# A decoder layer on one core: the first two tiles' attention scores issued among the last batch's projections

**Profiler page.** One profiled execution on the slowest core, in us unless ns is written; L12 is line 12 of the kernel. 1 busy time (PEld: TensorE's weight loads), 2 busy tenths in 40 slices (PEclk: granted clock), 3 DMA queues, 4 the chain that ended last, 5 costly groups with the idle time before them and its releaser, 6 DMA issues.

```text
span 439.5 us, 7306 instructions
## 1 busy us (share of the span) xinstructions
PE 413.0 (94%) x2156; PEld 332.4 (76%) x2157; DVE 275.8 (63%) x681; ACT 209.2 (48%) x368; POOL 131.0 (30%) x126
## 2 busy tenths in 40 slices
PE   3998999899999998999999999999999999999990
PEld 2786565467677777868878888888888888888880
DVE  4278774668777748654746776655665666566650
ACT  3111433574655554232353775566555655565550
POOL 3032342110100110687850133223322322232232
PEclk9999999999999999999999999999999999999997
DMA  8999430000000045333359233333333333333322
GB/s 237 379 335 297 179 107 1 12 21 12 12 20 12 1 173 210 122 120 135 130 190 290 62 61 54 56 53 52 59 58 49 59 52 56 49 59 53 43 25 24
DMA packets 37274, 43.06 MB, mean 98 GB/s; under 512 B 3329, under 2 KB 30593, under 8 KB 37249
## 3 DMA queue, kind: packets, MB, share of 16 engines
q1 hardware_dynamic: 29952, 33.39, 24.1%
q0 software_dynamic: 7152, 9.34, 12.7%
q10 hardware_dynamic: 144, 0.00, 0.0%
HBM read 26.14 MB, written 16.59 MB: 97 GB/s over the span
## 4 chain that ended last, share of the span: by engine, by line
PE 58%; issue 20%; POOL 10%; DVE 6%; DMA 2%; ACT 2%; POOLq 1%; SPq 0%; DVEq 0%
PE bank L1087 36%; POOL slot_in L452 9%; PE bank L1375 9%; PE bank L1378 4%; PE bank L1362 4%; PE bank L1341 2%; PE bank L1269 2%; PE bank L1094 1%; POOL rs L417 1%; DVE st L683 1%; DMA x<-in_x 1%; DMA slot_in<-rows_all,slot 1%; ACT L579 1%; DVE work L720 0%; DVE work L884 0%
## 5 line engine op out<-in xcount | busy, mean ns | idle before, releaser
L462 POOL DMA_INDIRECT out<-sh_act,index x39 | 60.5, 1552 | 145.9 <-ACT sh_act L632 140.1
L1042 DVE TENSOR_TENSOR down_rest<-ew_down,down_high 128x1024 fp32r<-128x1024 f32 x39 | 47.7, 1226 | 66.8 <-ACT down_high L625 66.8
L1087 PE MATMUL bank<-ew_high,row_high 128*128 x156 | 64.9, 416 | 0.0
L1087 PE MATMUL bank<-ew_high,row_rest 128*128 x156 | 61.6, 395 | 0.0
L1087 PE MATMUL bank<-ew_rest,row_high 128*128 x156 | 61.5, 395 | 0.0
L632 ACT ACTIVATE sh_act<-bank,work 128x256 f32<-128x256 f32 x39 | 18.6, 476 | 71.1 <-DMA out<-sh_act,index 42.9
L417 POOL TENSOR_TENSOR rs<-mv,minus_half 128x1 f32<-128x1 f32 (+1 forms) x24 | 17.9, 747 | 109.1 <-DVE mv L691 109.1
L452 POOL DMA_INDIRECT slot_in<-rows_all,slot x32 | 39.5, 1235 | 26.1 <-DVE rows_all L951 16.7
L625 ACT ACTIVATE down_high<-ew_down 128x1024 fp32r x39 | 41.3, 1062 | 8.9 <-issue 7.8
L1375 PE MATMUL bank<-down_high,hidT_high 128*128 128x256 f32 x156 | 38.9, 282 | 0.7 <-ACT hidT_high L619 0.7
L1375 PE MATMUL bank<-down_rest,hidT_high 128*128 128x256 f32 x156 | 38.7, 281 | 0.0
(11 more groups left out here) (171 smaller groups left out, 825.3 us busy)
## 6 DMA issues: line engine op xcount, KB each, us to landing
slot_in<-pad_row SPq DMA_DIRECT2D x1, 5031.0 KB, 27.3
work<-slot_in SPq DMA_DIRECT2D x39, 129.0 KB, 2.0
ew_gu<-in_gate_w SPq DMA_DIRECT2D x8, 512.0 KB, 8.9
ew_gu<-in_up_w SPq DMA_DIRECT2D x8, 512.0 KB, 9.6
ew_down<-in_down_w SPq DMA_DIRECT2D x8, 512.0 KB, 4.4
x<-in_x SPq DMA_DIRECT2D x4, 512.0 KB, 8.4
out<-x SPq DMA_DIRECT2D x4, 512.0 KB, 3.2
ctx_late<-in_ctxT SPq DMA_DIRECT2D x3, 512.0 KB, 8.8
```

The costliest lines, as they stand in the source:

```text
L462: nc.gpsimd.indirect_dma_start(out=sums, out_offset=bass.IndirectOffsetOnAxis(ap=index[:, r:r + 1], axis=0), in_=ex_y[:, r % 2, :], in_off ...
L1042: tt(down_rest[par][:, :], ew_down[:, e, :], down_high[par][:, :], ALU.subtract).then_inc(s_dr, 1)
L1087: ins = mm(dst, lhsT, rhs, start=(n == 0), stop=(n == len(pairs) - 1))
```

**Timings so far.**

- time, median of 3: 441.1 us (439.87 to 442.02)
- profiled execution, its own time: 441.33 us
- its span: 439.5 us
- TensorE busy: 413.0 us (94%)
- VectorE busy: 275.8 us (63%)
- ScalarE busy: 209.2 us (48%)
- GpSimd busy: 131.0 us (30%)
- mean granted TensorE clock: 0.994

**Reference program.**

```python
u = silu(einsum('tbd,ed->bte', LN(x), W_in) + b_in)      # then a decaying sum over dim 0 of x (4 batches)
x = x + tanh(einsum('tbd,ed->tbe', h, W_out) + b_out)
Q = LN(x) @ Wq.T + bq;  K = ctx @ Wk.T + bk;  V = ctx @ Wv.T + bv
x = x + softmax(where(mask, -1e9, Q @ K.T / sqrt(256))) @ V
x = x + shared(LN(x)) + sum over the 2 best of 8 experts    # x is (4, 512, 256), ctx (4, 512, 256)
```

**Modification.** The scores of tiles 0 and 1 go to banks 4 and 5 in place of 0 and 1 (`scores_bank`). On TensorE the `query` of batch 1 is moved behind the last `first_turn`, `scores(0)` ahead of the turned queries of batch 2, `scores(1)` behind the `query` of batch 2, and the turns, scores and products with V of tiles 0 and 1 are put around the turn and the `query` of the last batch, which now uses banks 6 and 7. On ScalarE and VectorE the lists are reordered to match, with the copies of turned queries and probabilities ahead of exponentials, and the products of `constant` of the first four tiles are written to a buffer that is free earlier, and made earlier.

```diff
--- before.py
+++ after.py
@@ -168,7 +168,6 @@
         bk_spread = view(7168, DC, P)
 
         wk_plain, wq_plain, w_qk, bk_wq = w1["w_k"], w1["w_q"], w1["w_q"], w1["w_k"][:, 0, :]
-        products = view(6144, QT, D)
 
         row_tile = view(0, 2, D)
         rowT = view(512, DC, P)
@@ -277,6 +276,10 @@
         s_added = sem("rows_added")
         block = ctx.enter_context(nc.Block())
 
+        def scores_bank(g):
+
+            return bank[4 + g] if g < 2 else bank[g % 2]
+
         def chunked(w):
             return w.rearrange("(c p) n -> p c n", p=P)
 
@@ -506,12 +509,16 @@
             tanh(0)
             for t in range(1, B):
                 copy_turned(xn0T[:, 0, :], 0, s_x0T, 2 * t + 1, s_x0Ta)
+                if t + 1 == B:
+                    query_bias(B - 3)
                 silu_u(t)
+                if t + 1 == B:
+                    break
                 copy_turned(xn1T[:, 0, :], 0, s_x1T, 2 * t - 1, s_x1Ta)
                 tanh(t)
                 if t == 1:
                     act.wait_ge(s_ac, 1)
-                query_bias(t - 1)
+                    query_bias(0)
 
             def fill(pair, par):
 
@@ -523,7 +530,7 @@
 
             def exp(g, par):
                 act.wait_ge(s_ntop, g + 1)
-                nc.scalar.activation(prob[:, par, :], bank[par][:, :], ACT.Exp, bias=neg_top[:, par:par + 1],
+                nc.scalar.activation(prob[:, par, :], scores_bank(g)[:, :], ACT.Exp, bias=neg_top[:, par:par + 1],
                                      scale=SCALE, accum_out=row_sum[:, par:par + 1]).then_inc(s_exp, 1)
 
             def probs_copy(g, par):
@@ -540,26 +547,33 @@
 
             fill(0, 0)
             fill(0, 1)
-            copy_turned(xn1T[:, 0, :], 2, s_x1T, 2 * B - 1, s_x1Ta)
+            copy_turned(xn1T[:, 0, :], 0, s_x1T, 2 * B - 3, s_x1Ta)
+            tanh(B - 1)
             exp(0, 0)
-            query_bias(B - 1, at=6)
-            fill(1, 0)
+            query_bias(B - 2)
             probs_copy(0, 0)
             exp(1, 1)
+            fill(1, 0)
+            copy_turned(xn1T[:, 0, :], 6, s_x1T, 2 * B - 1, s_x1Ta)
+            probs_copy(1, 1)
             fill(1, 1)
-            probs_copy(1, 1)
             exp(2, 0)
             fill(2, 0)
 
             act.wait_ge(s_shw, 16 * 3)
             for i in range(2):
                 nc.scalar.activation(sh_high[:, i, :], sh_gu[:, i, :], ACT.Copy).then_inc(s_swh, 1)
+            query_bias(B - 1, at=6)
+            exp(3, 1)
+            probs_copy(2, 0)
+            fill(2, 1)
             row_copy(0)
+            row_copy(1)
 
             def feat_split(t):
                 nc.scalar.activation(feat_high[:, :, :], qT_featT[t][:, :, :], ACT.Copy).then_inc(s_fh, 1)
 
-            for g in range(2, NT - 2):
+            for g in range(3, NT - 2):
                 probs_copy(g, g % 2)
                 exp(g + 1, (g + 1) % 2)
                 row_copy(g - 1)
@@ -734,7 +748,7 @@
                 dve.wait_ge(s_st1, 2 * t + 2)
                 norm_moments(QT, st1, mv1, s_mv1, s_ve1, t)
 
-            def constant(g):
+            def constant(g, products=view(6144, QT, D)):
                 dve.wait_ge(s_xn1, g // QT + 1)
                 if g >= QT:
                     dve.wait_ge(s_c, g - QT + 1)
@@ -778,13 +792,22 @@
             for t in range(1, B):
                 more = t + 1 < B
                 copy_turned(xn0T[:, 1, :], 1, s_x0T, 2 * t + 2, s_x0Tv)
-                if t == 1:
-                    second_stats(0)
+                if not more:
+
+                    dve.wait_ge(s_bw, 1)
+                    dve.wait_ge(s_ac, 1)
+                    constant(0, view(0, QT, D))
+                    constant(1, view(0, QT, D))
+                second_stats(t - 1)
+                if more:
+                    dve.wait_ge(s_x[t + 1], 16)
+                    norm_stats(batch_tiles(x, t + 1), st0, s_st0)
+                else:
+                    constant(2, view(0, QT, D))
+                    constant(3, view(0, QT, D))
                 query_norm(t - 1)
                 if more:
                     value(t + 1, 0)
-                    dve.wait_ge(s_x[t + 1], 16)
-                    norm_stats(batch_tiles(x, t + 1), st0, s_st0)
                 sum_h(t, 0)
                 if more:
                     dve.wait_ge(s_st0, t + 2)
@@ -793,13 +816,8 @@
                 if more:
                     first_norm(t + 1)
                     value(t + 1, 1)
-                copy_turned(xn1T[:, 1, :], 1, s_x1T, 2 * t, s_x1Tv)
-                sum_z(t)
-                second_stats(t)
-            dve.wait_ge(s_bw, 1)
-            dve.wait_ge(s_ac, 1)
-            for g in range(QT):
-                constant(g)
+                    copy_turned(xn1T[:, 1, :], 1, s_x1T, 2 * t, s_x1Tv)
+                    sum_z(t)
 
             def softmax_front(pair, par, last):
 
@@ -808,7 +826,8 @@
                 dve.wait_ge(s_fill, g + 1)
                 if last is not None:
                     inverse(g - 1, last)
-                nc.vector.tensor_tensor_reduce(bank[par][:, :], bank[par][:, :], mask_fill[:, par, :], 1.0, LOWEST,
+                masked = scores_bank(g)[:, :]
+                nc.vector.tensor_tensor_reduce(masked, masked, mask_fill[:, par, :], 1.0, LOWEST,
                                                ALU.add, ALU.max, top[:, par:par + 1]).then_inc(s_top, 1)
                 dve.wait_ge(s_top, g + 1)
                 nc.vector.tensor_scalar(neg_top[:, par:par + 1], top[:, par:par + 1], -SCALE, None,
@@ -849,9 +868,11 @@
                 if 2 * pair + par + QT < NT:
                     constant(2 * pair + par + QT)
 
+            softmax_front(0, 0, None)
+            copy_turned(xn1T[:, 1, :], 1, s_x1T, 2 * B - 2, s_x1Tv)
+            sum_z(B - 1)
+            second_stats(B - 1)
             query_norm(B - 1)
-            softmax_front(0, 0, None)
-            copy_turned(xn1T[:, 1, :], 3, s_x1T, 2 * B, s_x1Tv)
             softmax_front(0, 1, 0)
 
             def shared_weights_rest(i):
@@ -863,7 +884,11 @@
                 nc.vector.tensor_tensor(feat_rest[t][:, :, :], qT_featT[t][:, :, :],
                                         feat_high[:, :, :], ALU.subtract).then_inc(s_fr, 1)
 
-            attend(0, 0, False)
+            residual(0, 0, False)
+            copy_turned(xn1T[:, 1, :], 7, s_x1T, 2 * B, s_x1Tv)
+            softmax_front(1, 0, 1)
+            normalised(0, 0, False)
+            constant(QT)
             attend(0, 1, False)
             shared_weights_rest(0)
             shared_weights_rest(1)
@@ -1109,9 +1134,12 @@
             def input_product(t):
                 pe.wait_ge(s_x0Ta, t + 1)
                 pe.wait_ge(s_x0Tv, t + 1)
-                if t >= 2:
-                    pe.wait_ge(s_q, 2 * t - 2)
+                if t == B - 2:
+                    pe.wait_ge(s_q, DC)
                 for m in range(DC):
+                    if t == B - 1:
+
+                        pe.wait_ge(s_q, DC + m + 1)
                     sum_over(bank[2 + m][:, :], [(cols(w1["w_in"], c, m), xn0T[:, c, :]) for c in range(DC)]).then_inc(s_up, 1)
 
             def value(t, half):
@@ -1175,22 +1203,20 @@
             pe.wait_ge(s_ctx[1], 16)
             value(1, 0)
             value(1, 1)
-            for t in range(1, B):
+            for t in range(1, B - 1):
                 first_turn(t)
-                if t + 1 < B:
-                    pe.wait_ge(s_ctx[t + 1], 16)
-                    value(t + 1, 0)
+                pe.wait_ge(s_ctx[t + 1], 16)
+                value(t + 1, 0)
                 input_product(t)
-                if t + 1 < B:
-                    value(t + 1, 1)
+                value(t + 1, 1)
                 query_turn(t - 1)
                 out_product(t)
-                query(t - 1)
-
+                if t == 1:
+                    query(0)
 
             def scores(g):
                 b, q = g // QT, g % QT
-                sum_over(bank[g % 2][:, :], [(cols(qT_featT[b], c, q), ctxT[b][:, c, :]) for c in range(DC)]).then_inc(s_sc, 1)
+                sum_over(scores_bank(g)[:, :], [(cols(qT_featT[b], c, q), ctxT[b][:, c, :]) for c in range(DC)]).then_inc(s_sc, 1)
 
             def probs_turn(g, par):
                 pe.wait_ge(s_exp, g + 1)
@@ -1224,17 +1250,36 @@
                 if g >= 1:
                     row_turn(g - 1, (g - 1) % 2, g >= 2)
 
+            first_turn(B - 1)
+            query(B - 3)
+            input_product(B - 1)
+            pe.wait_ge(s_v, 2 * B - 1)
             scores(0)
+            query_turn(B - 2)
+            out_product(B - 1)
+            query(B - 2)
+            pe.wait_ge(s_v, 2 * B)
             scores(1)
-
+            pe.wait_ge(s_q, 2 * B - 3)
+            probs_turn(0, 0)
+            scores(2)
+            pv(0, 0, 0)
+            pe.wait_ge(s_z, 2 * B)
+            query_turn(B - 1, at=6)
             pe.wait_ge(s_q, 2 * B - 2)
-            query_turn(B - 1, at=2)
-            pe.wait_ge(s_z, 2 * B)
```

(16 more changed lines are left out.)

**After the run.** Change in run time: -1.2%.

The changed kernel takes 435.93 us (median of 4 runs, 435.19 to 436.29) beside 441.14 us for the kernel before: 5.2 us less, a ratio of 0.9882 with a 95% interval of 0.9854 to 0.9909. The profiled execution took 435.97 us, with a span of 434.0 us and a mean granted clock of 0.992.

The account below looks back on a forecast made before the run. The prediction took TensorE to bound the kernel where the change acts. It set 4.5 us recoverable against 0.6 us of new waits, 3.9 us in sum, and forecast 437.2 us, range 435.2 to 439.6 us.

Parts of the forecast that it names:

- main cause: Between 60 and 101 us TensorE bounds the kernel; the change leaves its work alone and moves whole products into its waits.
- Filled waits around the last batch: TensorE's waits of 0.83, 0.69, 0.87 and 0.45 us would each have 1.7 us or more of other work ahead.
- 4.5 us recoverable: TensorE, 60 to 101 us: 3.41 us of waits, raised to 4.5 because modelled matmul ends hide part of each.
- 0.6 us of new waits: Loss set against the gain: small waits from ScalarE's crowded list, with the 1.28 us table load behind the last Tanh.
- It should shift as a block: Everything behind, from the attention to the scatter of rows and experts, starts from the attention's end and keeps the gain.
- The strongest way to the other side: Crossed ScalarE and VectorE lists stall TensorE 5 us or more, giving about 442 to 443 us; slower by over 0.5%: 0.04.

**Why the prediction was right in its main cause and its range, and short in its size.**

**The main cause.** The kernel is 5.2 us faster (435.93 us against 441.14, ratio 0.9882, interval 0.9854 to 0.9909) because TensorE, which works through its list in order and bounds the kernel, no longer waits in two stretches. From the third output product to the turn of tile 3's probabilities the same products took 44.02 us in the kernel before and 39.33 us after, 4.69 us less, and TensorE, busy for 40.60 us of it before, was busy for all of it after, at full clock in both. Another 1.13 us were won in the first stage, by the order of two steps on VectorE. In the traces the work behind kept the gain but for 1.0 us.

**Filled waits around the last batch.** The prediction named four waits of TensorE (0.83 us ahead of the last input product, 0.69 us ahead of the last output product, 0.87 us ahead of the last batch's query product, 0.45 us ahead of the first router product) and said that moved products would cover them. All are gone. With the query product of batch 1 put back alone, the 0.83 us wait returned with one of 0.23 us behind it, and this stretch took 1.81 us longer. The kernel took 436.94 us, 1.0 us more by the medians, and the intervals overlap, so here the trace decides. It can, as kernels with the same lists in this stretch agree in it within 0.02 us (44.02 and 44.00 us, 39.33 and 39.32 us). With the attention of tiles 0 and 1 put back behind the last query product, and ScalarE's list arranged for it, waits of 1.66 and 0.88 us stood around the last batch's turn, the stretch took 3.31 us longer, and the kernel stood 3.0 us over the changed one. Those two parts carry most of the gain around the last batch. They don't simply add, as 1.81 and 3.31 are 5.12 us against 4.69 in all. What tile 0's early scores are worth alone was not tried, so that they are what fills the 0.69 us ahead of the last output product is argued from the lists and not shown.

The Trainium skill, "Trainium Architecture — The Big Picture", section "Inside one NeuronCore", says that each engine has its own instruction stream and that the engines meet only at semaphores. The traces agree for ScalarE: in the slow variant told of below, TensorE had turned tile 2's probabilities by about 93.2 us, and ScalarE made their copy only at 96.53 us, behind two other steps of its list, though it stood idle for 0.57 us between those two.

**4.5 us recoverable.** The prediction put the 3.41 us in which TensorE was not busy down to its four waits. They add up to 2.84 us only. The kernel before had a fifth, of 0.42 us, ahead of the turn of the last batch's rows, which the prediction left out:

```profile
81.37 1.06 PE L1094 MATMUL bank<-ident,ew_gu 128*128 128x128 f32 x8 [0.42 <-DVE ew_gu L696]
```

It then raised 3.41 to 4.5, since modelled ends of matmuls hide part of a wait, without working out how much. The start times give 4.69 us, and the busy shares alone would have been 1.3 us short, so the direction was right; that the term came out within 0.2 us is partly luck. By start times the steps with the four waits took about 3.5 us longer than the same steps without a wait, the one with the fifth about 0.6 us, and the first router product about 0.4 us (97.58 to 98.33 us, against 93.28 to 93.64 in the kernel after).

**0.6 us of new waits.** The prediction set this against the gain, for ScalarE's list, with the table load of 1.28 us behind the last Tanh. This term was wrong: no such wait arose in that stretch. The load came at 73.53 us, the exponential at 74.82 us, and TensorE turned those probabilities at 77.10 us with no wait. The Trainium skill, "ScalarE: Activation LUTs", section "What ACT_TABLE_LOAD costs", gives about 1283 ns for the load, as the trace has it, and a drain of about 1380 ns on top, 2.66 us in all. Here 1.31 us lie between the end of Tanh and the start of the exponential, so the measurement decides, and the drain is not seen.

**The step that was missing.** The prediction counted nothing ahead of the last batch. The diff also moves the statistics of the next batch's rows ahead of the norm of the queries, in both rounds of VectorE's list that have a next batch. In the kernel before VectorE was idle for 1.13 us for GpSimd's inverse root of the variances and then made 1.40 us of statistics, while TensorE waited 1.17 us for what stood behind them. That one edit in the kernel before gave 440.11 us against 441.08 (ratio 0.9978, interval 0.9964 to 0.9993), and shortened the stretch from the turn of batch 1 to the third output product by 1.24 us. Undone in the changed kernel, it brought back 1.18 us there and another 1.17 us in the next round, and the kernel took 437.50 us. With 4.7 + 1.1 the sum would have been 5.8 us, not 3.9, against 5.2 measured.

**"It should shift as a block".** The prediction let everything behind the attention keep the whole gain. It nearly did. At the start of the experts' work the changed kernel was 6.49 us ahead (236.11 us against 242.60), of which 0.68 us date from before anything that the change touches. At the end it was 5.5 us ahead. Most of the loss is one wait, for the loads of the experts' down weights. The waits of ScalarE in the kernel before (us in total, times, longest):

```profile
ACT down_high L625 <- DMA ew_down<-in_down_w: 1.2, 1, 1.2
```

and in the kernel after:

```profile
ACT down_high L639 <- DMA ew_down<-in_down_w: 1.9, 1, 1.9
```

Over seven traces, of the two kernels and five variants, this wait went from 1.18 to 2.46 us, and the time from tile 3's turn to the end followed it, from 339.1 to 340.7 us. It was long in the kernel before with its statistics first (2.21 us) and short in two variants of the changed kernel (1.21 and 1.35 us), so it does not follow the change. Each of these is one execution of one kernel, and what makes the loads land earlier or later stays open.

**The strongest way to the other side.** The prediction feared crossed lists on ScalarE that would stall TensorE by 5 us or more. It did not happen in the changed kernel, but such a list can cost time: with the attention of tiles 0 and 1 put back and the copy of tile 2's probabilities left behind an exponential and the split of weights, one wait of 2.02 us arose, and the kernel took 441.61 us, as slow as before. Moving that copy ahead took this wait away: the ratio to the kernel before fell from 1.0012 to 0.9949.

**What to carry to other kernels.**

Where one in-order engine bounds the time, list all its waits, check that they add up to the idle time, size them by start times and not by busy shares, and put independent products into each. In the traces every wait brought back lengthened its stretch by at least its own length. The medians moved by less in two of the runs (1.6 us for 2.5, and 1.0 for 1.8), which their intervals allow. The order of the other engines' lists then decides: put what the bounding engine needs next (copies of turned data) ahead of what it needs later, and put other work into a helper's own waits. Read the whole diff for moved steps ahead of the place it is named after; one of 1.2 us stood there.

**What the runs showed of the hardware.**

The same load of down weights kept ScalarE waiting for between 1.18 and 2.46 us in seven traces, each of another kernel, and the first 30 us of the span, with identical work, took from 29.90 to 31.41 us. Together these make up to 2.8 us. The 23 runs of the kernel before that stood beside four of the experiments spread as far, from 439.78 to 442.62 us. That is more than several effects in this study, so effects of 1 us were read from stretches between fixed points of a trace, beside the medians.
